# Two attentions with their 16 units each as a loop on the engines, and written out one by one

### What does this kernel compute?

```
x = x + ga * scan(...);  x = x + gb * mixture(...)            # layer 0
h = layernorm(x) * (1 + ca) + sa
x = x + ga * attention_with_bias(h)                            # layer 1: 16 heads of 8, 1024 keys
h = layernorm(x) * (1 + cb) + sb
x = x + gb * block(h)                                          # block: causal attention, 16 heads of 8, then experts

att = softmax(q @ k.T / sqrt(8) + bias[head, key - query])     # with bias: by distance, all keys
att = softmax(q @ k.T / sqrt(8)), keys after the query masked  # causal
o   = (att @ v) @ Wo
```

### What was edited?

`units` goes through all 16 units in a Python loop when the program is built. `b` and `g` are then plain numbers in every unit, every wait has a constant value, and none of the engines has a loop in the attentions.

```diff
         def units(eng, one):
 
 
-            one(0, 0)
-            with eng.Fori(0, B - 1) as b:
-                for g in range(1, NG):
+            for b in range(B):
+                for g in range(NG):
                     one(b, g)
-                one(b + 1, 0)
-            for g in range(1, NG):
-                one(B - 1, g)
```

### What did one profiled run look like?

How to read it: one execution, slowest core, us unless ns; L and a number is a source line. 1 busy time by engine, 2 the same in 40 slices (tenths; PEclk the granted TensorE clock), 3 DMA queues, 4 the chain that set the end, 5 groups by cost and what they waited for, 6 DMA issues and landing times. The chain is left out here.

```text
span 2161.4 us, 44387 instructions
## 1 busy us (share of the span) xinstructions
PE 1726.3 (80%) x14756; PEld 776.0 (36%) x14756; DVE 1528.8 (71%) x2661; ACT 1183.4 (55%) x2278; POOL 845.2 (39%) x1066
## 2 busy tenths in 40 slices
PE   5799999987899989989998536988988887600992
PEld 2666666652122222222222223333333332500772
DVE  4768888878899989989897177776777772570224
ACT  3222222232689878878888533676676776300332
POOL 1100000024477777777777533121111221156354
PEclk8799999997799999999999867898899997555996
DMA  2193000004001001001100315111111110401444
GB/s 77 60 138 78 0 0 0 0 12 140 15 21 35 19 20 37 19 20 27 28 19 5 79 26 154 27 37 24 33 37 37 35 24 14 126 33 55 124 138 139
DMA packets 93747, 103.32 MB, mean 48 GB/s; under 512 B 27137, under 2 KB 61649, under 8 KB 93041
## 3 DMA queue, kind: packets, MB, share of 16 engines
q1 hardware_dynamic: 89456, 92.33, 17.6%
q0 software_dynamic: 4096, 8.43, 1.1%
HBM read 63.65 MB, written 36.80 MB: 46 GB/s over the span
## 5 line engine op out<-in xcount | busy, mean ns | idle before, releaser
L1178 DVE TENSOR_REDUCE ba_at_top<-ps 128x2 f32<-128x1024 f32 x512 | 592.8, 1219 | 36.3 <-PE ps L1078 30.9
L1215 ACT ACTIVATE ba_at_ring<-ps 128x512 f32<-128x512 f32 x1024 | 556.6, 596 | 98.2 <-PE ps L1104 86.3
L1262 POOL TENSOR_TENSOR ba_at_ring<-ba_at_ring,rb_near 128x256 f32<-128x256 f32 (+2 forms) x640 | 480.0, 783 | 199.0 <-ACT ba_at_ring L1215 198.6
L1178 DVE TENSOR_REDUCE ca_at_top<-ps 128x2 f32<-128x1024 f32 (+3 forms) x384 | 352.7, 955 | 86.3 <-PE ps L1078 42.5
L1215 ACT ACTIVATE ca_at_ring<-ps 128x512 f32<-128x512 f32 (+3 forms) x768 | 335.5, 490 | 132.0 <-PE ps L1104 123.1
L1078 PE MATMUL ps<-kop,qop 48*128 48x512 bf16 (+3 forms) x1792 | 345.4, 386 | 65.4 <-DVE ba_at_top L1178 31.1
L1104 PE MATMUL ps<-qop,kop 49*128 49x512 bf16 (+3 forms) x1792 | 343.7, 380 | 60.5 <-DMA qop<-ca_at_negm 14.3
L1123 PE MATMUL ps<-ba_at_ring,ba_at_low 128*32 128x256 f32 (+2 forms) x4096 | 339.4, 405 | 18.1 <-ACT ba_at_osb L1200 15.6
L1104 PEld LDWEIGHTS ps<-qop,kop 49*128 49x128 bf16 x1792 | 86.7, 93 | 442.0 <-ACT ba_at_ring L1215 245.7
L1255 POOL TENSOR_SCALAR_AFFINE_SELECT ca_at_ring<-ca_at_ring 128x512 f32<-128x512 f32 x128 | 81.3, 636 | 417.5 <-ACT ca_at_ring L1215 417.5
L520 ACT ACTIVATE gm_sg<-ps,gm_bias 128x512 f32<-128x512 f32 x128 | 88.0, 687 | 236.3 <-PE ps L460 236.3
(11 more groups left out here) (316 smaller groups left out, 1696.3 us busy)
## 6 DMA issues: line engine op xcount, KB each, us to landing
cs_fc<-in_fc_w SPq DMA_DIRECT2D x32, 256.0 KB, 2.8
qk_parts<-ba_at_ring SPq DMA_DIRECT2D x24, 256.0 KB, 3.6
qop<-qk_parts SPq DMA_DIRECT2D x64, 96.0 KB
kop<-qk_parts SPq DMA_DIRECT2D x64, 96.0 KB
qk_parts<-ca_at_ring SPq DMA_DIRECT2D x24, 256.0 KB, 3.6
ex_xi<-expert_rows_in SPq DMA_DIRECT2D x16, 258.0 KB, 3.1
expert_rows_in<-gm_zero SPq DMA_DIRECT2D x1, 4096.0 KB
expert_rows_out<-gm_zero SPq DMA_DIRECT2D x1, 4096.0 KB
```

The costliest lines, as they stand in the source:

```text
L1178: nc.vector.tensor_reduce(top[:, k0 // CH, 2 * pair:2 * pair + 2, i], k.ps[:, slot:slot + 2, 0:k1 - k0], AX.X, ALU.max).then_inc(a_read, 1)
L1215: nc.scalar.activation(ring[:, t % RING, 0:q1 - q0], k.ps[:, B_BANK + bank_of(g, t), 0:q1 - q0], ACT.Exp).then_inc(exped, 1)
L1262: ins = nc.gpsimd.tensor_tensor(w, w, a.near[:, g * HG + j, lo - (i - 1) * P:hi - (i - 1) * P], ALU.mult)
```

### How fast was the old version?

| | us |
|---|---|
| three timed runs | 2148.72, 2156.62, 2158.24 |
| median | 2156.62 |
| the profiled execution | 2163.23 |
| its span, first to last instruction | 2161.4 |
| PE busy (matmuls) | 1726.3 (80%) |
| DVE busy | 1528.8 (71%) |
| ACT busy | 1183.4 (55%) |
| POOL busy | 845.2 (39%) |

### What did the forecast say?

DVE was taken as nearly full in the first attention, the PE-ACT-DVE handing on as the limit in the second. Gains of 21.72 + 9.21 = 30.93 us, from the median 2156.62, gave 2126 us; range 2118 to 2134.

### What happened to the run time?

Run time went down by 1.2%.

| | before | after |
|---|---|---|
| median of the timed runs, us | 2155.48 | 2127.23 |
| lowest to highest | 2148.72 to 2158.24 | 2122.95 to 2134.23 |
| the profiled execution | 2163.23 | 2126.91 |
| its span | 2161.4 | 2125.2 |

The change makes the kernel faster: the ratio of after to before is 0.9877, with a 95% interval of 0.9841 to 0.9912. The forecast was 2126.

What follows compares the result with a forecast made beforehand.

Steps and rivals of the forecast that it cites:

- The back edges: Both attentions: removing the loop's two taken branches saves 15.41 us in the second and 7.45 in the first.
- Constant waits, second attention: Second attention: without register instructions ahead of waits, twelve units take 28.21 us each, giving 6.31 us beside the edges.
- Constant waits, first attention: First attention: ten looped windows without an edge gain only 1.76 us, as register work hides behind DVE's reduces.
- The clock in the first attention: First attention: all twelve units taken at 40.97 us, as in both windows after the loop, which had the clock drop.
- the rival that leaves the clock alone: First attention: no clock drop at unit starts, units of 40.05 us, gain 41.97, time 2114.7 us; chance 0.14.
- forecast of 9.21: First attention: gain in us with all twelve units at 40.97, from back edges (7.45) and constant waits (1.76).
- the gap isn't the branch's: Rival at the back edges: something else there makes PE wait, only 8.07 us gained, time 2148.6; chance 0.06.
- The long drops: Rival, first attention: every unit start draws a 10.20 us clock drop, a loss of 8.9, time 2165.5; chance 0.04.
- straight code would be read too late: Rival, both attentions: PE meets unarrived code once a unit, about 3.6 us each in 24 units, time 2212; chance 0.05.

Runs made afterwards that it cites:

- e3_hint: Kernel before, loop and registers kept, with each engine given a hint for the branch back: 2133.91 us, ratio 0.9907.
- e4_pe_flat: Kernel before with PE alone written out, the other engines keeping their loop with register waits: 2143.66 us, ratio 0.9922.
- e8_near_edge: Changed kernel plus a two-pass loop on PE in each unit around a repeated pair of score matmuls: 2141.32 us in a single run.
- e10_earlier: Changed kernel with the first attention's transposition of the maxima, and the far blocks following it, one turn earlier: 2102.35 us, ratio 0.9717.
- e1_ba_flat: Kernel before with only the first attention written out, the second keeping its loop: 2149.44 us, ratio 0.9958.
- e5_pe_hint: Changed kernel in which PE alone has the loop with its registers and the hint: 2139.23 us in one run.

### Why was the prediction right, and where it wasn't?

**The back edges: right.** The gap of 2.9 to 3.7 us belongs to the taken branch back over four units, and goes when the branch goes; with the branch announced the first attention has none, and the second waits 0.99 and 1.30 us. `e3_hint` gained some 20 us, where the prediction had 15.41 + 7.45 = 22.86. The prediction put it down to PE's branch. With PE alone written out, in `e4_pe_flat`, about half of it stayed in the second attention, and in the first ACT's own gap showed.

That a taken branch costs this as such, wherever it goes, is ruled out by the times of PE's compare-and-branch: 3.42 to 4.12 us at the edges of the kernel before, 0.34 to 1.67 at the same edges in `e3_hint`, 0.22 to 0.35 in `e8_near_edge`.

**Constant waits, second attention: right.** 6.31 us predicted, 12 x (28.72 - 28.15) = 6.8 measured, about half of it PE's and half ACT's.

**Constant waits, first attention: the step that failed.** The prediction took "register work hides behind DVE's reduces, and its cover stays", from 32 x 1219 ns = 39.0 of 40.05 us. But neighbouring reduces overlap: the earlier trace rows itself gives 592.8 us busy for 512 of them, 1.158 us each and 37.05 a unit. With its other work DVE was busy 37.91 of the 40.05 us and idle for 2.1. Of the idle time 1.4 us are one wait, ahead of the negation, for PE's transposition. So DVE wasn't full, and what it waits for can lengthen the unit: ACT's registers did so by 0.46 us in every undisturbed unit, 5.5 us in twelve. `e10_earlier` shows it from the other side: a transposition placed earlier made the unit still shorter, with the same reduces.

**The clock in the first attention: between two cases.** 40.97 was taken for all twelve units. Five took that, with the low clock, and seven went without it, as in the rival that leaves the clock alone. That is why 18.27 us came of a forecast of 9.21: at 40.05 us, the price that the rival gave, the seven are worth 6.4 of the 9.1 between them, and the registers that the prediction costed at nothing there give the rest, six of the seven units being at 39.6. How many units keep the clock isn't settled by the form: of the twelve in `e1_ba_flat` it was one.

**The other rivals.** That the gap isn't the branch's fell with `e3_hint`. The long drops did not come in after's first attention, but two units of `e5_pe_hint` and one of `e8_near_edge` had one of 10.2 us, so they belong to the range. That straight code would be read too late for PE itself fell: PE has no idle time above 1 us without a named cause in after's attentions, and `e1_ba_flat` has it at the loop's edges alone (3.37 and 2.86 us at the branch, 1.84 just behind it each time). The rival left out one path: the code's transfers run beside SP's small DMAs, and one of them (0.02 MB) stands among the four issues, of 3.25 us, in the window of 30.99.

**The sum was nearer than its terms.** By its own account the profiled execution should have come to 2132.3 us; it came to 2126.91, since the twelve units gave 9.8 more than forecast (40.70 for 30.93) and the other stretches took back 4.5. The prediction then took off 6.6 because the profiled execution of before stood that far above its median; after's stood at its median. The two errors cancel, and leave 1.2 us between forecast and time. That closeness is luck; the gain, 28.25 us between the medians against 30.93 forecast, is near mainly because the edges, 22.86 of it, were costed about rightly.

### What carries over to other kernels?

The loop over four units cost 2.9 to 3.7 us of idle time on PE at each back edge, taken here for the fetching of the code, and 3.4 to 23.9 us of low TensorE clock on top; with PE written out ACT idled 1.59 us at one of its own. A hint on the branch took most of that away (some 20 us), and writing the loop out took the register instructions ahead of the waits away as well (0.46 and 0.57 us a unit). Whether an engine is full is read from its busy time and not from a mean duration times a count: here neighbouring reduces overlap, and 512 of 1.219 us are 592.8 us busy. Once the obvious gaps are gone, look at the short waits that come in every unit, and not only at the long ones that stick out: two of them, of 1.5 and 0.7 us, gave another 23.4 us in the twelve units of both attentions, after the 40.7 of the change itself.

### What did the runs show of the hardware?

- A taken branch back over four units: 2.9 to 3.7 us of idle time on PE, with four transfers of instructions in 3.58 us of it; with the branch announced, none in the first attention, and 0.99 and 1.30 us in the second, which end with a DMA. The branch itself took 3.42 to 4.12 us, announced 0.34 to 1.67. A taken branch to code a few instructions away: 0.22 to 0.35 us, no gap.
- In these attentions the granted clock fell to 0.50 for 3.4 to 23.9 us behind waits of PE of 0.7 to 3.7 us, though not behind each of them. The slow clock can cost more than the wait: of the 9.84 us at the second attention's first edge 3.67 are the gap. In the first attention 3.4 us of it make a unit 1.4 us longer.
- Register instructions ahead of the waits, none of which the profile counts as busy, cost 0.46 us in a unit of 39.6 and 0.57 in one of 28.15.
- Four DMA issues of SP took 2.65 us, two took 1.14.
